# The queries' low part made in quarters, and the wait for the row of maxima moved

### Which function is being tuned?

```
q = (layernorm(x) @ Wq), k = ctx @ Wk, v = ctx @ Wv     # 16 heads of 64
q = rms_norm(q, q_norm_w); k = rms_norm(k, k_norm_w)
scores = einsum("bhld,bhsd->bhls", q, k) / 8, masked past lens[b]
x = x + (softmax(scores) @ v) @ Wo
x = x + self_attention(layernorm(x)); x = x + ffn(layernorm(x))
```

### Which lines change?

`q_lo` of the next batch is made in four instructions of 128x256, one in each of the steps 7 to 10, each after the step's `split_lo` and ahead of its `shift`. ScalarE's `split_q_hi` moves from step 9 to step 6. The semaphore `q_ready` counts four per batch. TensorE's wait for `row_saved` of batch p-1 in step 5 is gone; instead `turn_row(b)`, the next instruction to write the bank, waits for `row_saved` of b-1.

```diff
+Q_PARTS = 4
-        q_hi_ready, q_ready = Turns(sem("q_hi_ready"), 2), Turns(sem("q_ready"), 2)
+        q_hi_ready, q_ready = Turns(sem("q_hi_ready"), 2), Turns(sem("q_ready"), 2, Q_PARTS)
...
-            def split_q_lo(p):
-                cols = bass.ds((p % 2) * HL, HL)
+            def split_q_lo(p, k):
+                at, width = k * HL // Q_PARTS, HL // Q_PARTS
+                cols = bass.ds((p % 2) * HL + at, width)
                 pool.wait_ge(q_hi_ready.sem, q_hi_ready.ended(p))
-                pool.tensor_tensor(q_lo[:, cols], q_plain[:, :], q_hi[:, cols], ALU.subtract).then_inc(q_ready.sem, 1)
+                pool.tensor_tensor(q_lo[:, cols], q_plain[:, at:at + width], q_hi[:, cols], ALU.subtract).then_inc(q_ready.sem, 1)
...
-                if on.queries and c == 10:
-                    split_q_lo(p + 1)
+                if on.queries and 7 <= c < 7 + Q_PARTS:
+                    split_q_lo(p + 1, c - 7)
...
-                if on.queries and c == 9:
+                if on.queries and c == 6:
                     split_q_hi(p + 1)
...
             def turn_row(b):
                 pe.wait_ge(best_row_ready.sem, best_row_ready.ended(b))
+                pe.wait_ge(row_saved.sem, row_saved.ended(b - 1))
                 pe.transpose(x_ps[0:BLOCKS, 0:P], best_row[:, :], ident[:, :]).then_inc(row_turned.sem, 1)
...
-                if on.rows and c == 5 and not draining(p):
-                    pe.wait_ge(row_saved.sem, row_saved.ended(p - 1))
```

### What does the profiler show before the change?

The page is one execution under the profiler, slowest core; times in us unless marked ns, Lnnn a source line. Parts: engine busy times, 40 slices in busy tenths (PEclk is TensorE's granted clock), DMA queues, the critical chain, the costliest instruction groups (busy, mean ns, idle before and its releaser), DMA issues. The chain is left out here.

```text
span 2510.1 us, 57306 instructions
## 1 busy us (share of the span) xinstructions
PE 2324.6 (93%) x16359; PEld 1926.5 (77%) x16359; DVE 2173.2 (87%) x3384; ACT 1328.5 (53%) x2566; POOL 1404.8 (56%) x1021
## 2 busy tenths in 40 slices
PE   6878999999999999999999999999999998999842
PEld 3656888888888888888888888888888877776522
DVE  6789999999999999999999999999999995477657
ACT  5744555555555555555555555555555545355440
POOL 3413666666666666666666666666666660011155
PEclk9999999999999999999999999999999999999965
DMA  2431122222222222222222222222222216220000
GB/s 90 168 103 46 45 56 52 52 52 52 52 52 51 52 57 55 52 51 51 51 56 56 52 52 53 61 55 51 52 52 52 51 36 203 97 69 2 2 1 17
DMA packets 441099, 145.04 MB, mean 58 GB/s; under 512 B 365344, under 2 KB 423616, under 8 KB 440896
## 3 DMA queue, kind: packets, MB, share of 16 engines
q1 hardware_dynamic: 440880, 143.50, 23.1%
q10 hardware_dynamic: 144, 0.52, 0.1%
HBM read 109.17 MB, written 34.73 MB: 57 GB/s over the span
## 5 line engine op out<-in xcount | busy, mean ns | idle before, releaser
L450 POOL TENSOR_TENSOR probs<-arena,best_all 128x1024 f32 (+2 forms) x397 | 945.4, 2381 | 587.2 <-DVE best L815 538.6
L1058 PEld LDWEIGHTS u_ps<-rows,probs 128*128 128x128 f32 x6656 | 799.0, 191 | 80.5 <-issue 41.1
L1058 PE MATMUL u_ps<-rows,probs 128*128 (+1 forms) x6656 | 814.5, 276 | 22.3 <-ACT probs L646 18.5
L800 DVE SCALAR_TENSOR_TENSOR arena<-s_ps,mask,rrms 128x512 f32 (+2 forms) x832 | 603.9, 727 | 111.9 <-PE s_ps L936 109.2
L646 ACT ACTIVATE probs<-probs 128x1024 f32<-128x1024 f32 (+1 forms) x416 | 440.4, 1060 | 400.3 <-POOL probs L450 389.1
L776 DVE TENSOR_REDUCE ssq<-squares 128x16 f32<-128x1024 f32 (+1 forms) x416 | 501.2, 1205 | 25.0 <-ACT squares L604 25.0
L815 DVE TENSOR_TENSOR best<-best,arena 128x1024 f32<-128x1024 f32 (+1 forms) x352 | 499.5, 1419 | 0.1
L604 ACT ACTIVATE squares<-k_ps 128x512 f32<-128x512 f32 (+1 forms) x832 | 451.5, 591 | 54.4 <-DVE ssq L776 28.0
L934 PE MATMUL k_ps<-w_hi,cT_hi 128*128 128x512 f32 (+1 forms) x832 | 362.5, 436 | 10.8 <-ACT squares L604 10.5
L598 ACT ACTIVATE cT_hi<-cT 128x128 fp32r<-128x128 f32 (+1 forms) x416 | 129.2, 311 | 419.5 <-DVE cT L771 418.5
L934 PE MATMUL s_ps<-q_hi,cT_hi 128*128 (+2 forms) x832 | 333.6, 401 | 12.2 <-DVE row_sb L833 9.5
(11 more groups left out here) (224 smaller groups left out, 2076.1 us busy)
## 6 DMA issues: line engine op xcount, KB each, us to landing
stage<-in_ctx SPq DMA_DIRECT2D x1536, 16.0 KB, 1.7
rows<-in_ctx SPq DMA_DIRECT2D x32, 768.0 KB
queries<-probs SPq DMA_DIRECT2D x16, 1024.0 KB, 4.0
q_plain<-queries SPq DMA_DIRECT2D x32, 512.0 KB, 3.4
best_all<-best_rows SPq DMA_DIRECT2D x31, 512.0 KB, 3.7
u_transposed<-uT_sb SPq DMA_DIRECT2D x124, 128.0 KB, 2.6
a_uT<-u_transposed SPq DMA_DIRECT2D x10, 1024.0 KB, 4.8
arena<-u_transposed SPq DMA_DIRECT2D x6, 1024.0 KB, 5.0
```

The costliest lines, as they stand in the source:

```text
L450: pool.tensor_tensor(probs[0:r, slot_of(c, PRING), :], scores_at(b, c), best_all[0:r, bass.ds((b % 2) * HL, HL)], ALU.subtract).then_inc(s ...
L800: dve.scalar_tensor_tensor(out=scores_at(p, c, h * HALF, HALF).rearrange("p (h l) -> p h l", l=L), in0=s_ps[h][0:r, :].rearrange("p (h l) ...
L1058: last = pe.matmul(u_ps[g // 3][:, at:at + UW], probs[0:r, s, g * P:(g + 1) * P], rows, start=(c == 0 and g % 3 == 0), stop=(c == NC - 1), ...
```

### How fast was the old version?

| | before |
|---|---|
| median of the runs | 2514.92 us |
| the profiled execution | 2512.21 us |
| its span | 2510.1 us |
| TensorE busy | 2324.6 us, 93% |
| VectorE busy | 2173.2 us, 87% |
| ScalarE busy | 1328.5 us, 53% |
| GpSimd busy | 1404.8 us, 56% |
| one batch, from one `q_lo` to the next (848.7, 909.64, 970.6 us) | 60.9 and 61.0 us |

### What did the forecast say?

TensorE was taken to bound the part that the change touches; 0.72 + 0.1 + 0.28 - 0.1 = 1.0 us a batch over some 29 batches gave 29 us, so 2486 us, range 2474 to 2501.

### Did it help?

The edit saved 1.8% of the run time.

The kernel after takes 2471.28 us, the median of six runs (2467.62 to 2475.1), against 2514.98 us for six runs of the kernel before: 43.7 us less, a ratio of 0.9823 with a 95% interval of 0.9812 to 0.9834. The two profiled executions took 2512.21 and 2475.1 us, so the traces account for 37.1 us; the rest of the 43.7 us lies in the spread of the runs.

A forecast was written before the change was run, and what follows sets the result against it.

The forecast's parts named there:

- the main loss: TensorE waiting behind the single q_lo on GpSimd; the step from 11 to 12 takes 0.72 us more, expected to be hidden.
- a later loss: A later small loss of about 0.2 us, where VectorE is still behind, expected to shrink to half.
- the row: TensorE's wait for the row: 0.19 us idle and 0.09 us on the first matmul, 0.28 us together, going entirely.
- ScalarE's 0.1: q_hi in step 6, just ahead of step 7's exponential and division with hardly any slack: 0.1 us taken off.
- Its mechanism: q_lo holds up VectorE's maximum (3.22 us, not about 1.2), GpSimd's shift waits for it, the exponential starts late, TensorE idles 0.48 us.
- the 1.5 us read from the trace beforehand: In an undisturbed step the exponential ends about 1.5 us before its matmuls, so the quarters' delay should be hidden.
- VectorE's loss: VectorE's total loss to q_lo stays nearly the same, but in four steps, the maximum put off at most about 0.6 us each.
- The case for a slower kernel: Four collisions leave VectorE, at 93% load, lagging; TensorE loses 0.3 us in each step: about 2519 us; slower 0.04.

### Why the gain was larger than the forecast

The forecast was 2486 us, by a gain of 29 us; the kernel gained 43.7 us and came out at 2471.28, below the range. The main cause of the gain is the queries' low part: with its quarters spread over four steps, the high part moved ahead of them and the row's wait left as it was, the kernel took 2483.49 us, 32.7 us less. The moved wait for the row of maxima alone gave 12.5 us (2503.65 us).

**What failed is the size of the terms beside the main one.** The forecast added up 0.72 us for the main loss, 0.1 for a later loss, 0.28 for the row and took 0.1 off for ScalarE: 1.0 us a batch. Measured were 0.75, 0.25, 0.37 and nothing off. The later loss is the largest miss, 0.15 us a batch: it was put at about 0.2 us, of which half would stay, without a reason given for the half, and all of its 0.25 us went. ScalarE's 0.1 and the row's 0.09 come next. The forecast also counted 29 batches where some 31 gained, which is 2 us more.

**The main term was right in size.** It said that TensorE stands behind the one long instruction on GpSimd, for 0.72 us a batch. The time from the score matmuls of step 11 to those of step 12 fell from 5.32 to 4.57 us, 0.75 us.

**Its mechanism was right in one half.** It said that the low part holds up VectorE's maximum, the maximum the shift, the shift the exponential and that TensorE. With the four pieces one behind the other in a single step, the maximum ended at 909.50 us, long before the shift, and TensorE still lost the same: 5.31 us for that step, 2509.69 us in all. What counts is the sum of 2.4 us of low part and 1.1 us of maximum, which run one after the other in either order, ahead of one shift. It makes the shift start 2.06 us late. TensorE notices only what exceeds a reserve: with 768 instead of 1024 columns the shift was 1.51 us late and the step took 4.75 us. From these two the reserve is 1.33 us, close to the 1.5 us read from the trace beforehand. A third kernel fits: with two halves in steps 9 and 10 the shift was 1.39 us late, and the step 0.06 us too long. One quarter stays under it in each step, even when it has to let the maximum pass. The forecast put a quarter at 0.6 us; it takes 0.75 us alone and 1.73 behind a maximum, the shift behind it starts 0.4 to 0.5 us late, and no step was longer for it.

**The term for the later loss was too small.** The forecast was a gain of 0.1 out of about 0.2 us. The step after 0 fell from 4.83 to 4.58 us, 0.25 us and all there was. This one is VectorE's lag. Held once for 2 us in step 10, it has the work on the root mean squares in steps 10 to 12 and comes to the last maximum of the batch still 0.62 us later, measured from the next batch's first score matmul, than with the quarters. The loss follows that lag: with two halves, and with four pieces in one step, the last maximum was 0.14 and 0.13 us earlier than before, and the step 0.15 and 0.14 us shorter. Which of TensorE's waits passes the lag on is not shown. With the whole low part in step 7, early enough for the lag to be worked off, the step after 0 took 4.58 us, although the main loss was there; with 768 columns in step 10 it took 4.82.

**The term for the row of maxima was too small.** It was put together from 0.19 us of idle time and 0.09 us on the first matmul, 0.28 us. Moved alone, the wait was worth 0.38 us behind step 4 and 0.10 behind step 5, of which 0.37 a batch stayed. The mistake was to read the wait from the idle time. A matmul is shown with 0.40 us while its successor may start after 0.23, so the first 0.17 us of a pause hide under the shown duration of the one before. The starts say it: 0.60 us from the last key matmul to the first score matmul where 0.24 is normal, and 0.33 to the next one where 0.23 is. The Trainium skill, in Perfetto Trace Analysis, section Identifying the Most-Contended Engine, warns that the busy time of pipelined matmuls is a poor measure of how near TensorE is to its limit; here the shown durations hid 0.18 of the 0.46 us.

**ScalarE's term was not there.** It took off 0.1 us for the high part, moved just ahead of the exponential and the division of step 7. With the quarters alone every step from 6 to 10 had the pace of before within 0.01 us. With both halves of the change the steps from 6 to 9 cost 0.05 us more together, but that comes with the row: with its wait alone moved, and the high part in its old place, they cost 0.07 us more.

**VectorE's loss was not kept but handed over.** The forecast had it nearly the same, in four parts. In fact the maxima are busy for 446.3 us instead of 499.5, and the queries' low part for 166.9 us instead of 76.7: with small pieces the maximum often comes first (73 of the 128 pieces took over 1.5 us), and GpSimd waits, which has the time. The case for a slower kernel, 0.3 us lost in each of four steps through a VectorE that can't keep up, did not come up: in the steps with the quarters TensorE goes at 4.55 to 4.59 us. (Its price was also added up a little high: 0.1 us lost over 29 batches gives 2518 us, not 2519.)

Term by term, 0.75 + 0.25 from the low part and 0.37 from the row are 1.37 us a batch against 1.0 forecast. The batches measure 60.95 and 59.59 us, 1.36 us apart; over 31 batches that is 42 us. What is left to win can't be read from TensorE's busy time, although it is shown busy for all 59.60 us of a batch: before, it was shown idle for only 0.69 us of 61, and 1.36 us were won. The step after 4 still takes 4.69 us where others take 4.55; whether that is a wait is not shown.

### What carries over to other kernels?

In this kernel an instruction of a side engine cost nothing up to the reserve of the step it stood in (1.33 us), and beyond it every part counted in full; so cut a long, rare one and spread the pieces over steps, since four pieces in one step gained only 6.5 us where the same four in four steps gained 32.7, and two halves in neighbouring steps still add up (22.1). A lag left behind on the engine that was held is a second price, paid steps later. Where two engines exclude each other, count the sum of both instructions as the delay of whatever waits for them. Read the price of a wait of TensorE from the distance of like matmuls, compared with the normal distance, and not from the idle time beside it: 0.28 us by the idle time and the longer matmul were 0.46 us by the starts.

### What did the hardware show?

VectorE's maximum of two SBUF operands and GpSimd's subtraction ran one after the other: 3.22 us instead of 1.2 for the maximum where it came second, and 1.72 instead of 0.75 us for the piece of 256 columns where that came second. Between two GpSimd instructions VectorE gets its turn, after the first of four pieces, and keeps GpSimd out until it has ended. That agrees with the Trainium skill, SBUF — State Buffer, section Who interferes with whom: a VectorE instruction with two SBUF inputs contends with a GpSimd instruction that reads SBUF, the port pair that they share is an exclusive lock, and the order of issue decides which of them stands. The `tensor_scalar` on the mean squares was held too: with the four pieces in one step it took 1.43 us and ended as the shift did, against 0.26 in the kernel before, where it came after the shift's end.

A duration in these traces includes the time that the instruction was shut out. The kernel after has GpSimd busy for 123 us more than before, and does no more arithmetic: 90 us of it came with the queries' low part, and 44 with the context's low part, which the row's moved wait alone had raised by 43.
